# Two rounds of row sums a unit, weight loads behind the third x tile, and three smaller reorderings in a sandwich-layer kernel on eight cores

**Profile.** How to read it: one execution, slowest core, us unless ns; L and a number is a source line. 1 busy time by engine, 2 the same in 40 slices (tenths; PEclk the granted TensorE clock), 3 DMA queues, 4 the chain that set the end, 5 groups by cost and what they waited for, 6 DMA issues and landing times.

```text
span 2780.3 us, 39754 instructions; the slowest of 8 cores (2772.4 to 2780.3 us)
## 1 busy us (share of the span) xinstructions
PE 2700.0 (97%) x13741; PEld 1209.2 (43%) x14010; DVE 1371.2 (49%) x1767; ACT 1455.8 (52%) x1545; POOL 107.1 (4%) x180
## 2 busy tenths in 40 slices
PE   5999999999999999999999999999999999999998
PEld 2444454454333333333333334544444444444443
DVE  3651555553888888888888885620000000000015
ACT  3665556665999999999999993320000000000011
POOL 0000000000000000000000000000000000011100
PEclk9999999999999999999999999999999999999999
DMA  7743433331111112211111103855343443359435
GB/s 171 188 116 74 135 130 128 127 132 42 21 13 16 21 28 28 39 28 32 28 32 28 43 9 78 190 92 90 63 76 67 70 74 63 61 97 134 74 52 197
DMA packets 100480, 214.65 MB, mean 77 GB/s; under 512 B 35304, under 2 KB 64488, under 8 KB 88752
## 3 DMA queue, kind: packets, MB, share of 16 engines
q0 software_dynamic: 50272, 91.91, 21.2%
q1 hardware_dynamic: 49584, 119.88, 14.8%
q10 hardware_dynamic: 432, 0.30, 0.0%
HBM read 281.62 MB, written 22.35 MB: 109 GB/s over the span
## 4 chain that ended last, share of the span: by engine, by line
PE 91%; ACT 3%; issue 2%; DVE 2%; DMA 1%; DVEq 0%; ACTq 0%; SPq 0%
PE S_ps L1239 16%; PE yT_ps L1196 15%; PE gu L1347 11%; PE opb L1364 11%; PE kq_ps L1097 11%; PE gu L1335 11%; PE v_ps L1070 7%; PE cps L1303 3%; PE dn_ps L1214 2%; PE tp_ps L1053 2%; ACT P_sb L954 1%; DMA xs<-x_my 1%; PE ssq_ps L1104 1%; PE gu L1351 1%; PE t_ps L1318 1%
## 5 line engine op out<-in xcount | busy, mean ns | idle before, releaser
L954 ACT ACTIVATE P_sb<-S_ps 128x1536 bf16<-128x1536 f32 (+1 forms) x683 | 933.5, 1473 | 56.8 <-PE S_ps L1239 53.2
L658 DVE TENSOR_TENSOR pacc_sb<-P_sb,pacc_sb 128x1536 f32<-128x1536 bf16 x320 | 562.5, 1758 | 65.6 <-ACT P_sb L954 44.2
L1239 PE MATMUL S_ps<-qth,KV_sb 128*128 128x512 bf16 x1997 | 545.3, 378 | 9.9 <-issue 4.3
L1196 PE MATMUL yT_ps<-P_sb,KV_sb 128*128 128x512 bf16 x2003 | 543.9, 379 | 1.4
L1011 ACT ACTIVATE hid<-gu 128x512 bf16<-128x512 f32 x86 | 51.3, 597 | 574.0 <-PE gu L1352 574.0
L756 DVE TENSOR_TENSOR hid<-hid,gu 128x512 bf16<-128x512 bf16 x86 | 59.1, 688 | 573.8 <-ACT hid L1011 573.8
L1347 PE MATMUL gu<-xn2T,wu_sb 128*128 128x512 bf16 x1351 | 309.7, 379 | 1.7
L1335 PE MATMUL gu<-xn2T,wg_sb 128*128 128x512 bf16 x1340 | 306.3, 379 | 1.5
L1196 PEld LDWEIGHTS yT_ps<-P_sb,KV_sb 128*128 128x128 bf16 x2048 | 199.5, 97 | 243.0 <-issue 1.1
L1364 PE MATMUL opb<-wdq_sb,hid 128*128 128x512 bf16 x1347 | 300.2, 379 | 1.5
L1239 PEld LDWEIGHTS S_ps<-qth,KV_sb 128*128 128x128 bf16 x2048 | 164.4, 97 | 308.9 <-issue 192.7
(11 more groups left out here) (138 smaller groups left out, 2153.5 us busy)
## 6 DMA issues: line engine op xcount, KB each, us to landing
xa<-x_my SPq DMA_DIRECT2D x50, 1024.0 KB, 5.7
wg_sb<-wg_r POOLq DMA_DIRECT2D x43, 512.0 KB, 7.4
wu_sb<-wu_r POOLq DMA_DIRECT2D x43, 512.0 KB, 9.4
xa2nd<-x_my SPq DMA_DIRECT2D x21, 1024.0 KB, 5.7
wdq_sb<-wd POOLq DMA_DIRECT2D x40, 512.0 KB, 11.4
KV_sb<-wq_r POOLq DMA_DIRECT2D x16, 512.0 KB, 7.7
rdn_sb<-rdd SPq DMA_DIRECT2D x32, 256.0 KB, 4.8
wo_sb<-woT POOLq DMA_DIRECT2D x16, 512.0 KB, 6.1
```

Of the source, the lines that this page charges most:

```text
L658: v.tensor_tensor(pacc_sb[:, :], P[:, :], pacc_sb[:, :], ALU.add).then_inc(pacc_done, 1)
L954: a.activation(P_sb[X % 8][:, 0:n], S_ps[X % 2][:, 0:n], AF.Exp).then_inc(e_done, 1)
L1196: mm = te.matmul(yT_ps[:, :], KVh[:, u // (2 * NKV), NT + kt * 128:NT + (kt + 1) * 128], P_sb[X % 8][:, (T % 3) * 512:(T % 3 + 1) * 512], ...
L1239: mm = te.matmul(S_ps[i % 2][:, (T % 3) * 512:(T % 3 + 1) * 512], KVh[:, h // NKV, kt * 128:(kt + 1) * 128], qth[h % 2][:, qb * 512:(qb + ...
```

**Old kernel.**

- times of three runs: 2782.3, 2889.16, 3122.05 us
- profiled execution, its own time: 2781.8 us
- span of its slowest core (all eight): 2780.3 us (2772.4 to 2780.3 us)
- TensorE busy: 2700.0 us, 97% of the span
- VectorE busy: 1371.2 us, 49%
- ScalarE busy: 1455.8 us, 52%
- TensorE on the chain that ended last: 91%
- granted TensorE clock, mean: 0.998 to 0.999

**Computes.**

```python
x = x + layernorm(attn(layernorm(x)))          # x: 1 x 8192 x 2048, f32
x = x + layernorm(ffn(layernorm(x)))

def attn(x):   # 16 query heads, 4 key/value heads, head size 128
    q, k, v = heads(x @ Wq.T), heads(x @ Wk.T), heads(x @ Wv.T)
    q, k = rms_norm(q), rms_norm(k)
    y = softmax(q @ k.T * HEAD_DIM ** -0.5) @ v
    vn = v / norm(v)                           # the token's own v
    y = y - sum(y * vn) * vn
    return merge(y) @ Wo.T

def ffn(x):    # DFF 5504, 8 experts, top 2, rank 8
    w = top2_weights(sigmoid(x @ W_router))
    gate = x @ W_gate + lora(x) + expert_lora(x, w)
    up   = x @ W_up   + lora(x) + expert_lora(x, w)
    hidden = silu(gate) * up
    return hidden @ W_down + lora(hidden) + expert_lora(hidden, w)
```

**Modification.**

- Start: GpSimd begins the weight loads only when the third x tile has landed. The fourth x tile (t = 3) is loaded, normalized and transposed in two halves. VectorE's order for the first tiles becomes statistics 2 after copy 0 and statistics 3 after copy 1. TensorE runs 32 and then 12 extra 128-column matmuls of `ones_sb`, whose result is not used, before the transposes of tiles 2 and 3.
- Batch five (b = 4): the copies of tile t + 2 stand ahead of the statistics of tile t + 4 on VectorE.
- Stage B: two rounds of row sums a unit (groups 8 to 11 of the unit, and group 16 to the end) in place of three; VectorE's twelve groups are 0 to 7 and 12 to 15. Where a unit's first tiles share a group of three with the unit before, VectorE adds that one tile or those two as well. The loads of `wo_sb` and of the first gate and up weights wait for the first round of the next unit in place of its second.
- Stage C: the division of the last unit moves from the end of stage B to behind the second statistics instruction of stage C's first tile.

```diff
@@ -212,7 +212,7 @@
     eye_in, ebias_in, consts_set = sem("eye_in"), sem("ebias_in"), sem("consts_set")
-    x_in = [sem(f"x_in{i}") for i in range(4)]
+    x_in, x3_in, xn3_half = [sem(f"x_in{i}") for i in range(4)], sem("x3_in"), sem("xn3_half")
     wv_in, wk_in = [sem(f"wv_in{i}") for i in range(4)], [sem(f"wk_in{i}") for i in range(NKV)]
     wq_in = [sem(f"wq_in{i}") for i in range(8)]
     a_var, a_neg, xn_done = sem("a_var"), sem("a_neg"), sem("xn_done")
@@ -280,29 +280,34 @@
     NKT = NU * NALL
     NX = (NKT + 2) // 3
     tiles = lambda X: range(3 * X, min(3 * X + 3, NKT))
-    DVE_X, ROUNDS, DOTS = [], {}, {}
+    DVE_X, ROUNDS, DOTS, SHARED, ADDED, nadd = [], {}, {}, {}, {}, 0
     LAST_X = [(NALL * u + NALL - 1) // 3 for u in range(NU)]
     for u in range(NU):
         xa_ = (NALL * u + 2) // 3
         inside = list(range(xa_, (NALL * u + NALL) // 3))
-        DVE_X.append([inside[i] for i in (0, 1, 4, 5, 6, 7, 8, 11, 12, 13, 14, 15)])
+        DVE_X.append([inside[i] for i in (0, 1, 2, 3, 4, 5, 6, 7, 12, 13, 14, 15)])
         end = LAST_X[u]
-        for lo, hi in ((xa_ - 1, inside[3]), (inside[9], inside[10]), (inside[16], end)):
-            ks = [T for X in range(max(lo, 0), hi + 1) if X not in DVE_X[u] for T in tiles(X) if T // NALL == u]
-            ROUNDS[hi] = (u, ks, hi == inside[3], hi == end)
+        for lo, hi in ((inside[8], inside[11]), (inside[16], end)):
+            ROUNDS[hi] = (u, [T for X in range(lo, hi + 1) for T in tiles(X) if T // NALL == u], hi == inside[11], hi == end)
+        if 3 * xa_ > NALL * u:
+            SHARED[u] = xa_ - 1
+        for n, X in enumerate([inside[1]] + ([xa_ - 1] if u in SHARED else []) + DVE_X[u][2:]):
+            ADDED[X] = nadd + n + 1
+        ADDED[inside[0]] = nadd + 1
+        nadd += len(DVE_X[u]) - 1 + (u in SHARED)
         if u >= 1:
             DOTS[inside[1]] = u - 1
-    NADD = len(DVE_X[0]) - 1
     assert sorted(T for u, ks, a, z in ROUNDS.values() for T in ks) == \
-        [T for T in range(NKT) if T // 3 not in DVE_X[T // NALL]]
+        [T for T in range(NKT) if T // 3 not in DVE_X[T // NALL] and T // 3 != SHARED.get(T // NALL)]
     ROUND_N = {X: i + 1 for i, X in enumerate(sorted(ROUNDS))}
     UNIT_R = [ROUND_N[LAST_X[u]] for u in range(NU)]
     SUMMED = {T // 3: ROUND_N[X] for X in sorted(ROUNDS) for T in ROUNDS[X][1]}
-    ADDED = {X: NADD * u + max(k, 1) for u in range(NU) for k, X in enumerate(DVE_X[u])}
     USED = {X: X + 1 for X in range(NX)}
     Y_N = {u: i + 1 for i, u in enumerate(u for u in range(NU) if u % 3 != 2)}
@@ -326,6 +331,10 @@
                 s.wait_ge(xn_done, t - 2 if t >= 7 else t - 3)
             if t == 4:
                 s.wait_ge(wv_in[2], 16)
+            if t == 3:
+                s.dma_start(out=xs[:, 0:1024], in_=x_my[t * 128:(t + 1) * 128, 0:1024]).then_inc(x3_in, 16)
+                s.dma_start(out=xs[:, 1024:D], in_=x_my[t * 128:(t + 1) * 128, 1024:D]).then_inc(x_in[3], 16)
+                continue
             s.dma_start(out=xbuf(t)[:, :], in_=x_my[t * 128:(t + 1) * 128, :]).then_inc(x_in[t % 4], 16)
@@ -391,6 +400,8 @@
     def gpsimd(g):
         for j in range(NKV):
+            if j == 0:
+                g.wait_ge(x_in[2], 16)
             g.dma_start(out=wk_sb[:, j * D:(j + 1) * D], in_=wk_r[j]).then_inc(wk_in[j], 16)
         for c in range(4):
             g.dma_start(out=cat(wv_sb[:, c * 4 * KV:(c + 1) * 4 * KV], 4), in_=rows(wvT)[:, 4 * c:4 * c + 4, :]).then_inc(wv_in[c], 16)
@@ -405,7 +416,7 @@
         for cb in range(NCB):
-            g.wait_ge(dn_done, UNIT_R[7 + cb] + 2)
+            g.wait_ge(dn_done, UNIT_R[7 + cb] + 1)
             g.dma_start(out=wo_sb[:, cb * D:(cb + 1) * D], in_=woT[cb * 128:(cb + 1) * 128, :]).then_inc(wo_in, 16)
         def gate_up(n):
@@ -419,9 +430,9 @@
             g.dma_start(out=cat(wdq_sb[n % 13][:, 0:nd * 512], nd),
                         in_=rows(wd[f0 * 128:(f0 + nd) * 128, j * 512:(j + 1) * 512])).then_inc(wd_in[n % 13], 16)
-        g.wait_ge(dn_done, UNIT_R[24] + 2)
+        g.wait_ge(dn_done, UNIT_R[24] + 1)
         g.dma_start(out=cat(wg_sb[0][:, :], NCB), in_=rows(wg_r[0])).then_inc(wgu_in[0], 16)
-        g.wait_ge(dn_done, UNIT_R[25] + 2)
+        g.wait_ge(dn_done, UNIT_R[25] + 1)
         g.dma_start(out=cat(wu_sb[0][:, :], NCB), in_=rows(wu_r[0])).then_inc(wgu_in[0], 16)
         g.wait_ge(corr_done, NU)
         g.dma_start(out=cat(rup_sb[:, :], NCB), in_=rows(rup)).then_inc(rup_in, 16)
@@ -461,8 +472,13 @@
             if t >= NALL:
                 return
             st = lnA[t % 4]
-            v.wait_ge(x_in[t % 4], 16 * (t // 4 + 1))
+            if t == 3:
+                v.wait_ge(x3_in, 16)
+            else:
+                v.wait_ge(x_in[t % 4], 16 * (t // 4 + 1))
             for k in range(4):
+                if t == 3 and k == 2:
+                    v.wait_ge(x_in[3], 16)
                 v.bn_stats(bst1[:, 6 * k:6 * k + 6], xbuf(t)[:, k * 512:(k + 1) * 512]).then_inc(dve_seq, dv.up())
             v.wait_ge(dve_seq, dv.n)
             v.bn_aggr(st[:, 0:2], bst1[:, :]).then_inc(a_var, 1)
@@ -520,10 +536,10 @@
         v.memset(ones_sb[:, :], 1.0).then_inc(consts_set, 1)
         x_stats(0)
         x_stats(1)
+        xT_out(0)
         x_stats(2)
-        xT_out(0)
+        xT_out(1)
         x_stats(3)
-        xT_out(1)
         xT_out(2)
         xT_out(3)
         for b in range(NB):
@@ -589,10 +605,13 @@
             if b != 4 and b != NB - 1:
                 xT_out(t + 1)
             scale(i - 1)
-            x_stats(t + 4)
-            xT_out(t + 2)
             if b == 4:
+                xT_out(t + 2)
+                x_stats(t + 4)
                 vnT_out(t - 1)
+            else:
+                x_stats(t + 4)
+                xT_out(t + 2)
             xT_out(t + 3)
             x_stats(t + 5)
             x_stats(t + 6)
@@ -643,6 +662,7 @@
             v.tensor_tensor(YT_sb[:, h * TPC + qb * 512: h * TPC + (qb + 1) * 512], yraw_sb[:, :], rdn_sb[:, :],
                             ALU.mult).then_inc(corr_done, 1)
+        pa = Tally()
         for u in range(NU):
             if u >= 1:
                 unit_end(u - 1)
@@ -652,17 +672,22 @@
                 if k == 0:
                     P0 = P
                 elif k == 1:
-                    v.tensor_tensor(pacc_sb[:, :], P0[:, :], P[:, :], ALU.add).then_inc(pacc_done, 1)
+                    v.tensor_tensor(pacc_sb[:, :], P0[:, :], P[:, :], ALU.add).then_inc(pacc_done, pa.up())
                 else:
-                    v.wait_ge(pacc_done, NADD * u + k - 1)
-                    v.tensor_tensor(pacc_sb[:, :], P[:, :], pacc_sb[:, :], ALU.add).then_inc(pacc_done, 1)
+                    v.wait_ge(pacc_done, pa.n)
+                    v.tensor_tensor(pacc_sb[:, :], P[:, :], pacc_sb[:, :], ALU.add).then_inc(pacc_done, pa.up())
                 if k == 1 and u >= 1:
                     project(u - 1)
+                if k == 1 and u in SHARED:
+                    n = 3 - NALL * u % 3
+                    acc = pacc_sb[:, 0:n * 512]
+                    v.wait_ge(pacc_done, pa.n)
+                    v.tensor_tensor(acc, P_sb[SHARED[u] % 8][:, 1536 - n * 512:1536], acc, ALU.add).then_inc(pacc_done, pa.up())
                 if k == 3 and u >= 1:
                     inverse(u - 1)
                 if k == 8 and u >= 1:
                     divide(u - 1)
-            v.wait_ge(pacc_done, NADD * (u + 1))
+            v.wait_ge(pacc_done, pa.n)
             for k in range(1, 3):
                 v.tensor_tensor(pacc_sb[:, 0:512], pacc_sb[:, 0:512], pacc_sb[:, k * 512:(k + 1) * 512], ALU.add).then_inc(dve_seq, dv.up())
                 v.wait_ge(dve_seq, dv.n)
@@ -672,7 +697,6 @@
         unit_end(NU - 1)
         project(NU - 1)
         inverse(NU - 1)
-        divide(NU - 1)
@@ -718,6 +742,8 @@
                 v.bn_stats(bst1[:, 6 * oc:6 * oc + 6], cps[(4 * t + oc) % 6][:, :]).then_inc(dve_seq, dv.up())
                 if oc == 0 and t >= 2:
                     router(t - 2)
+                if oc == 1 and t == 0:
+                    divide(NU - 1)
             v.wait_ge(dve_seq, dv.n)
             v.bn_aggr(ln1[b][:, 0:2], bst1[:, :]).then_inc(c_var, 1)
             v.wait_ge(c_rstd, t + 1)
@@ -831,6 +857,10 @@
             a.wait_ge(act_seq, ac.n)
             if t >= 2:
                 a.wait_ge(xtr_done, 2 * (t - 1))
+            if t == 3:
+                a.activation(xn[1][:, 0:1024], xs[:, 0:1024], AF.Identity, scale=st[:, 3:4], bias=st[:, 5:6]).then_inc(xn3_half, 1)
+                a.activation(xn[1][:, 1024:D], xs[:, 1024:D], AF.Identity, scale=st[:, 3:4], bias=st[:, 5:6]).then_inc(xn_done, 1)
+                return
             a.activation(xn[t % 2][:, :], xbuf(t)[:, :], AF.Identity, scale=st[:, 3:4], bias=st[:, 5:6]).then_inc(xn_done, 1)
         def v_out(t):
@@ -1044,8 +1074,13 @@
         def x_transposes(t):
             if t >= NALL:
                 return
-            te.wait_ge(xn_done, t + 1)
```

(12 more changed lines are left out.)

**Estimate beforehand.** The prediction took TensorE, busy for 97% of the span, to bound the kernel. Terms of 11 + 10 + 2 + 1 = 24 us off the undisturbed 2781.8 us gave 2758 us, between 2740 and 2782 us.

**After the run.** The kernel now needs 0.83% less time.

The changed kernel takes 2759.09 us (median; 2780.98 us is the lowest time of the kernel before in the same comparison). The ratio is 0.9917, interval 0.9903 to 0.9931: 0.83% faster, some 23 us. The median of 2889.16 us that stands for the kernel before holds disturbed runs, so the change is read against its undisturbed times, about 2781 us, as the prediction did.

The account below looks back on a forecast made before the run.

Parts of the forecast that it names:

- stage B: Stage B: one three-pass round replacing two two-pass rounds saves 0.32 us a unit, 10 us in 32 units.
- Its split: Stage B rounds: a pass costs 0.22 us, within the 0.32 us a unit saved by 0.76 instead of 1.08 us.
- The start: Kernel start: TensorE begins key products sooner, gaining 11 us, with 5 to 14 possible.
- 1.5 us for faster matmuls: Kernel start: about 1.5 us gained from full-speed matmuls, since the first ones took 0.43 us each.
- an allowance for waits on weights: Kernel start: DMA work stays the same, wv's third quarter lands near 41.77 us, so v may wait; no separate size.
- the first product near 26 us: Kernel start: with tile 3 landed by about 16 us, the first key product can begin near 26 us, not 38.03.
- the pace that the prediction named: Kernel start: after tile 3 lands by about 16 us, VectorE's statistics and copies set the pace.
- Batch five and stage C: Batch five has at most 2.7 us to give, stage C part of another 2.7; taken as 2 and 1 us.
- The named danger: Stage B: eight additions in a row leave VectorE behind, its sum over 1 us late every unit; with ring waits, 40 us.

**Why the total came out near the forecast, and which terms did not.**

**The main cause of the outcome is stage B.** The change merges two of three interruptions by row sums, and saves 11.1 us there (989.7 to 978.6 us); with only that part of the change the kernel took 2770.05 us, 10 to 11 us less than before. The prediction worked out 0.32 us a unit, 10 us in 32 units, from the time that the rounds hold TensorE; measured were 0.35 us a unit. Its split was off: it put 0.22 us down to the pass of four matmuls that goes and 0.10 us to the start of a round. With the same matmuls cut into one more round, the stage took 5.5 us longer, 0.17 us a unit, so a start is about half of the gain. That the other half is the pass follows by subtraction; it was not measured alone.

**The start: the term that failed, 11 us taken and 6.3 us measured.** The prediction took tile 3 as landed by about 16 us, VectorE's statistics and copies as the pace from there, and the first key product near 26 us; with 1.5 us for faster matmuls, and an allowance for waits on weights, it kept 11 us. The failed step is the first product near 26 us: it began at 29.8 us (mean), 7.8 us earlier than before in place of some 12. The four x tiles did move faster alone: on core 3 tile 3 was there at 19.4 us, while on core 2 before its statistics waited for it until 28.44 us. But its landing was not what held it. VectorE reached it only at 22.37 us, behind the statistics and copies of the tiles ahead of it; on this core these began with the first tile at 9.31 us, no earlier than with the weights beside it (8.16 us on core 2 before), and from then on VectorE waited 0.16 us for x. So the pace that the prediction named counts from the first tile, 21.3 us to the first product, and not 10 us from the last. No run shortened that chain.

The 1.5 us for faster matmuls came to 0.6 us (the first v product begins 8.4 us earlier, the first key product 7.8 us). The prediction had read the slow products from one core; on three of eight they already ran at full clock before, and on three of eight the extra matmuls did not keep the clock up.

Of the 8.4 us, 6.3 us were left at tile 8. That loss of 2.1 us the prediction had foreseen, as the DMA work stays the same and v may wait for wv, and by its own numbers its 11 us left some 2.5 us for it (12 + 1.5 - 11). It falls on five of eight cores; on the other three nothing was lost. Three runs bear on it. With the start's part alone tile 8 begins 6.6 us earlier and the kernel takes 9 us less. With x tile 4 released two parts of wv earlier, TensorE waits 8.9 us for wv on core 5, where it had not waited for wv, and the kernel takes 6.7 us more. Without the extra matmuls TensorE gets to the first v product 2.0 us later and is only 0.3 us later at tile 8. So on the late cores the transfers up to some 50 us set the time. The Trainium skill (DMA: Bandwidth & Descriptors, section "Issuing engines are not separate DMA queues") says that DMAs run on the same 16 engines and interleave, whichever engine started them. The trace agrees: with SyncE's load of x tile 4 out at 39.4 us in place of 43.4 us on core 5, GpSimd's last two parts of wv landed late enough there to cost those 8.9 us.

**Batch five and stage C: 3.4 and 3.0 us, where 2 and 1 were taken.** The waits were read rightly (2.7 us each), but a wait is not all that went with it. This is TensorE of the kernel before on core 2, at the two places, batch five first (timeline):

```profile
305.09 1.86 PE L1053 MATMUL tp_ps<-eye_sb,xn 128*128 128x128 bf16 x16 [2.72 <-DVE xnT_sb L485]
...
306.74 4.39 PE L1070 MATMUL v_ps<-wv_sb,xnT_sb 128*128 128x512 bf16 x16
...
1710.58 0.61 PE L1270 MATMUL ctp<-eye_sb,xn2b 128*128 128x128 bf16 x8 [2.74 <-ACT xn2b L992]
1711.03 5.30 PE L1303 MATMUL cps<-wo_sb,YT_sb 128*128 128x512 bf16 x16
```

And the same work in the changed kernel on core 3 (timeline):

```profile
297.93 1.06 PE L1088 MATMUL tp_ps<-eye_sb,xn 128*128 128x128 bf16 x16
...
299.04 3.61 PE L1105 MATMUL v_ps<-wv_sb,xnT_sb 128*128 128x512 bf16 x16
...
1688.81 0.61 PE L1313 MATMUL ctp<-eye_sb,xn2b 128*128 128x128 bf16 x8
...
1689.26 3.62 PE L1346 MATMUL cps<-wo_sb,YT_sb 128*128 128x512 bf16 x16
```

Behind each wait TensorE ran for a while at the lower of its two clock levels (granted clock 0.50 from 305 to 308 us on core 2 before): 16 products took 5.30 us in place of 3.62 in stage C, 4.39 in place of 3.61 in batch five. Not every core fell (stage C before took from 124.4 to 129.3 us), but all cores take 124.2 or 124.3 us in the changed kernel's profiled execution. It is not sure to stay so: without the extra matmuls at the start, which leaves stage C's code as it is, one core took 128.2 us. The division gave its part by place: two of the four statistics now stand ahead of it. With these two parts alone the kernel took 4.5 us less.

**The total was right by luck: the errors cancel.** For the start, stage B, batch five and stage C the terms were 11, 10, 2 and 1 us; measured were 6.3, 11.1, 3.4 and 3.0 us. The start gave 4.7 us less than its term and the three others together 4.5 us more, so the forecast of 2758 us met 2759.09 us. Against the 2781.8 us from which the sum starts the forecast is 0.9% less, and 0.83% was measured.

**The named danger came only in a small part.** VectorE was to fall behind with eight additions in a row, hold up the ring of `P_sb` buffers and bring its sum over 1 us late, for 40 us in all. In the unit read the sum was 0.86 us early, and no wait for it stands among TensorE's waits. (The prediction gave the kernel before about 1.6 us to spare; in the unit that ends near 1125 us on core 2 it was 0.86 us there too: VectorE's last instruction ended at 1124.42 us and TensorE took the sum in at 1125.28 us.) The ring waits are there, but they sum to 7.0 us of ScalarE's time, and VectorE's slack is nearly spent: it waited 44.2 us for exponentials before its additions in the kernel before, and waits 6.1 us in the changed one.

**What to carry to other kernels.**

Price an interruption of a pipelined stream by its start as well as by its work: merging two short rounds into one gained about as much by the start that went as by the matmuls. When a load is moved forward, count the work behind it from the first tile on: the last tile can be there before the engine is free for it. A reordering of loads in a stretch where the DMA engines are full moves waits from one consumer to the next, so look for the last transfer that the stretch needs before counting an earlier first product as gain. And when a wait of TensorE is removed, count the slower products behind it too, if the kernel before shows them.

**What the runs showed of the hardware that was not expected.**

ScalarE nearly bounds stage B. In the changed kernel the exponentials keep it busy for 930.3 us and it is idle for 49.3 us before them, 979.6 us in all, where the stage takes 978.6 us. While the exponentials stay as they are, less work on TensorE can gain at most those 49.3 us, and 7.0 of them end with VectorE. It shows in TensorE's rows of stage B: behind a round the groups begin 1.30 and 1.32 us apart (1100.71, 1102.01, 1103.33), and then 1.34 and 1.35 us apart (1104.67, 1106.02), near ScalarE's own 930.3 / 683 = 1.36 us a group.

The clock did not fall on every core that waited. On core 3 of the changed kernel 16 products behind a wait of 3.46 us took 5.52 us, and the granted clock was 0.71 from 60 to 70 us; on cores 1, 2 and 5, behind waits of 1.92 us, it stayed at 1.00. The length of the wait does not decide it alone: on core 0 the products behind 2.44 us took 3.62 us, at full clock, and on core 7 those behind 1.97 us took 5.30 us. The Trainium skill (TensorE: Matmul & The Clock Gate, section "What's actually happening") states two levels, 1.2 GHz when idle and 2.4 GHz when busy. The rows agree: the shares between 0.5 and 1 are means over a stretch that holds both, and within a row the products take 0.43 us or 0.22 us each.
